# Loading and splitting the attention weights of one stage inside the stage before it

**Trace summary.** The page is one execution under the profiler, slowest core; times in us unless marked ns, Lnnn a source line. Parts: engine busy times, 40 slices in busy tenths (PEclk is TensorE's granted clock), DMA queues, the critical chain, the costliest instruction groups (busy, mean ns, idle before and its releaser), DMA issues.

```text
span 3285.6 us, 38515 instructions
## 1 busy us (share of the span) xinstructions
PE 2416.6 (74%) x12378; PEld 1999.7 (61%) x12378; DVE 2309.6 (70%) x4028; ACT 1791.0 (55%) x3425; POOL 851.5 (26%) x2430
## 2 busy tenths in 40 slices
PE   3244454632555579999999996489999469999998
PEld 2133343421443567788887875378778358888887
DVE  7878989898499766777776766567777745445443
ACT  3659889899199415555555552156666234333332
POOL 1025545456035212223232220123223210000000
PEclk7677686866765699999999995589999779999999
DMA  4000000000025115444444420132222054223232
GB/s 180 16 1 0 0 0 1 0 0 1 15 107 198 61 51 151 121 141 121 141 124 135 128 91 9 46 77 59 58 53 64 17 192 156 91 98 117 94 109 67
DMA packets 93988, 253.82 MB, mean 77 GB/s; under 512 B 17692, under 2 KB 18972, under 8 KB 86628
## 3 DMA queue, kind: packets, MB, share of 16 engines
q1 hardware_dynamic: 91236, 243.00, 23.8%
q0 software_dynamic: 2560, 8.42, 0.7%
HBM read 162.20 MB, written 22.05 MB: 56 GB/s over the span
## 4 chain that ended last, share of the span: by engine, by line
PE 56%; DVE 26%; ACT 9%; issue 3%; POOL 3%; DMA 2%; SPq 1%; POOLq 0%; DVEq 0%; ACTq 0%; PEldq 0%
PE ps L92 14%; PE ps L94 13%; PE ps L93 13%; ACT b_junk L805 5%; DVE b_junk L1291 5%; DVE c_junks L1450 4%; PE ps L2223 3%; PE ps L2062 3%; PE ps L2041 2%; PE ps L2365 2%; DVE g_pT_lo L1779 1%; PE ps L2213 1%; PE ps L2214 1%; DVE ln_stats L1131 1%; DVE b_top L1277 1%
## 5 line engine op out<-in xcount | busy, mean ns | idle before, releaser
L805 ACT ACTIVATE b_junk<-b_z,b_tk 128x2048 int8<-128x2048 f32 x260 | 516.7, 1995 | 28.7 <-POOLq L565 25.2
L1291 DVE TENSOR_SCALAR_CACHE_REDUCE b_junk<-b_z,b_tk 128x2048 int8<-128x2048 f32 x156 | 360.4, 2342 | 42.4 <-POOL b_tk L581 41.9
L630 POOL TENSOR_SCALAR e_p<-e_p,e_st 128x512 f32<-128x512 f32 x256 | 172.9, 697 | 555.9 <-DVE e_st L1579 555.9
L949 ACT ACTIVATE e_p<-ps,e_st 128x512 f32<-128x512 f32 x256 | 173.9, 686 | 144.5 <-DVE e_st L1568 144.4
L2062 PE MATMUL ps<-b_tout,xT_hi 128*128 128x512 f32 x256 | 128.1, 500 | 139.3 <-DVE xT_lo L1307 139.3
L664 POOL TENSOR_SCALAR g_p<-g_p,g_st 128x128 f32<-128x128 f32 (+3 forms) x256 | 131.6, 534 | 312.2 <-DVE g_st L1760 312.2
L1574 DVE TENSOR_TENSOR e_pT_lo<-ps,e_pT_hi 128x512 fp32r<-128x512 f32 x256 | 173.9, 680 | 46.9 <-ACT e_pT_hi L955 43.0
L579 POOL TENSOR_SCALAR b_tk<-b_tk 128x1 f32<-128x1 f32 x364 | 121.3, 333 | 221.4 <-ACT b_junk L805 178.4
L1098 ACT ACTIVATE h_sg<-ps 128x512 f32<-128x512 f32 (+1 forms) x80 | 44.3, 553 | 242.0 <-PE ps L94 241.9
L1049 ACT ACTIVATE g_p<-ps,g_st 128x128 f32<-128x128 f32 (+3 forms) x256 | 131.6, 526 | 80.7 <-DVE g_st L1755 80.7
L1871 DVE TENSOR_TENSOR h_h<-ps,h_sg 128x512 f32<-128x512 f32 (+1 forms) x80 | 50.9, 636 | 171.7 <-ACT h_sg L1098 171.5
(11 more groups left out here) (463 smaller groups left out, 8262.9 us busy)
## 6 DMA issues: line engine op xcount, KB each, us to landing
h_w<-in_l_blob SPq DMA_DIRECT2D x80, 512.0 KB, 3.7
e_g<-e_g_kept SPq DMA_DIRECT2D x32, 1024.0 KB, 6.1
e_qkw<-e_qkw_kept SPq DMA_DIRECT2D x32, 640.0 KB, 4.3
h_w<-in_l_blob SPq DMA_DIRECT2D x80, 256.0 KB
e_xs<-e_q_hi SPq DMA_DIRECT2D x128, 128.0 KB, 2.3
w_blob<-in_l_heads SPq DMA_DIRECT2D x8, 1728.0 KB, 9.7
e_g_kept<-w_g SPq DMA_DIRECT2D x8, 1024.0 KB, 6.1
e_xs<-e_k_hi SPq DMA_DIRECT2D x64, 128.0 KB, 2.3
```

The source lines that it names most:

```text
L630: pool.tensor_scalar(p, p, e_st[:, h % 2, 8 + t:9 + t], 1.0, ALU.mult, ALU.mult).then_inc(sem("e_scaled"), 1)
L805: act.activation(b_junk[:, g, :], b_z[:, i % 2, g, :], ACT.Sign, bias=cand[:, g:g + 1], scale=-1.0 if g == 1 else 1.0, accum_out=cnt[:, g: ...
L949: act.activation(e_p[:, h % 2, t, :], ps[:, (h * TB + t) % 3, :], ACT.Exp, bias=e_st[:, h % 2, t:t + 1], accum_out=e_st[:, h % 2, 4 + t:5 ...
L1291: dve.tensor_scalar(b_junk[:, g, :], b_z[:, i % 2, g, :], cand[:, g:g + 1], 0.0, ALU.is_ge, ALU.add, accum_out=cnt[:, g:g + 1])\
```

**Timings so far.**

| what | us |
|---|---|
| median of 3 runs | 3283.62 |
| lowest and highest of the 3 | 3281.08, 3283.78 |
| the profiled execution: its own time | 3287.32 |
| its span, from first to last instruction | 3285.6 |

**Computes.**

```
# sixth: a gated, routed low-rank update (8 experts)
x_diff = (x_ - select_mean_diff) / norm(...)
score = (select_weight @ x_diff)**2 summed; gate = sigmoid(slope * (score - center))
x = x + tanh(g_ffn[2]) * ((1 - top) * x_ + top * (bias + degen @ (upd @ (x_ - debias))))
# seventh: causal attention with 16 heads of 32, keys and values from ctx_512 (4, 512, 128)
qp = q @ Wq.T;  kv = ctx_512 @ Wkv_expand.T;  k, v = split(kv)
out = softmax(causal(qh @ kh.T / sqrt(32))) @ vh
x = x + tanh(g_xattn[3]) * (out @ Wout.T)
```

**Change tried.**

- The weights of stage g, its stacked tensors, its zeros, its mask and `g_ctxT` get memory of their own ("FG"), below both stages, and `g_w` becomes a tensor of its own.
- SyncE no longer waits for the end of stage f before it sends Wq: it goes right behind the six transfers of stage f.
- ScalarE makes the high part of one weight at the start of each of the first three turns of stage f. VectorE makes the low part of one at the start of the second, third and fourth turn. The next weight is sent when the one before is used.
- GpSimd writes mask and zeros in stage f, behind its first `ln_rstd`; its loop over the other three is written out.
- At the start of stage g ScalarE still makes the two small bf16 tiles, and VectorE waits for them before it signals that the weights are ready.

```
+        m = mem("FG")
+        g_w = m("g_w", [P, C, D])[:, :, :]
+        g_wq_hi, g_wq_lo = m("g_wq_hi", [P, C, D], F32R), m("g_wq_lo", [P, C, D], F32R)
...
         # SyncE
-                sp.wait_ge(sem("stage_done"), 24)
                 for n, src in enumerate(("l3_wqT", "l3_woT", "l3_wkvT")):
-                    sp.wait_ge(sem("g_raw_used"), n)
+                    if n:
+                        sp.wait_ge(sem("g_raw_used"), n)
                     sp.dma_start(g_w if n < 2 else ..., inp[src]).then_inc(sem("g_in"), 16)
         # GpSimd
-                with pool.Fori(0, B) as i:
-                    norm_pool(pool, "f", i)
-                end_stage(pool, 5)
-            if stages > 6:
+                norm_pool(pool, "f", 0)
                 k(pool.memset(g_mask[:, :], 0.0))
                 pool.affine_select(out=g_mask[:, :], ...).then_inc(sem("g_mask"), 1)
                 for v in (*g_vs, ...g_q3, g_k3):
                     k(pool.memset(v.bitcast(F32), 0.0))
                 pool.sem_inc(sem("zeros"), 4)
+                for i in range(1, B):
+                    norm_pool(pool, "f", i)
+                end_stage(pool, 5)
         # ScalarE, in stage f
+                def g_weight_scalar(n):
+                    act.wait_ge(sem("g_in"), 16 * (n + 1))
+                    act.activation((g_wq_hi, g_wo_hi)[n][:, :, :], g_w, ACT.Copy).then_inc(sem("weights_hi"), 1)
                 for i in range(B):
+                    if i < 3:
+                        g_weight_scalar(i)
                     act.wait_ge(sem("f_z"), i + 1)
                     act.activation(f_g[:, 1, :, :], f_g[:, 0, :, :], ACT.Exp, scale=-1.0).then_inc(sem("f_e"), 1)
         # VectorE, in stage f
+                def g_weight_vector(n):
+                    dve.wait_ge(sem("weights_hi"), HI_BEFORE["g"] + n + 1)
+                    dve.tensor_tensor(low[:, :, :], g_w, high[:, :, :].bitcast(F32), ALU.subtract).then_inc(sem("g_raw_used"), 1)
                 for i in range(B):
+                    if i:
+                        g_weight_vector(i - 1)
                     f_gate_vector(i)
         # VectorE, in stage g
-                for n, (dst, hi) in enumerate(((g_wq_lo, g_wq_hi), (g_wo_lo, g_wo_hi))):
-                    ...
                 dve.wait_ge(sem("weights_hi"), HI_BEFORE["g"] + 5)
-                dve.tensor_tensor(g_wkv_lo[:, :], ...).then_inc(sem("weights"), 1)
+                dve.wait_ge(sem("g_raw_used"), 3)
+                dve.sem_inc(sem("weights"), 1)
```

More of the change, by code:

```diff
@@ L291, in program @@
         e_g_kept = nc.dram_tensor("e_g_kept", (E_HEADS // 2, P, 2, 2 * D), F32, kind="Internal").ap()
+        m = mem("FG")
+        g_w = m("g_w", [P, C, D])[:, :, :]
+        g_wq_hi, g_wq_lo = m("g_wq_hi", [P, C, D], F32R), m("g_wq_lo", [P, C, D], F32R)
+        g_wo_hi, g_wo_lo = m("g_wo_hi", [P, C, D], F32R), m("g_wo_lo", [P, C, D], F32R)
+        g_wkv_hi, g_wkv_lo = m("g_wkv_hi", [P, 2 * D], F32R), m("g_wkv_lo", [P, 2 * D], F32R)
+        g_ctxT = m("g_ctxT", [P, 2, S])
+        g_q3, g_k3 = m("g_q3", [P, 2, 4, S], F32R), m("g_k3", [P, 2, 4, S], F32R)
+        g_v_hi, g_v_lo = m("g_v_hi", [P, TB, 4, G_V], F32R), m("g_v_lo", [P, TB, 4, G_V], F32R)
+        g_mask = m("g_mask", [P, P])
         m = mem("F")
@@ L312, in program @@
         g_p = m("g_p", [P, 2, G_P])
[L313 to L316, removed]
         g_ctx_hi, g_ctx_lo = m("g_ctx_hi", [P, 2, S], F32R), m("g_ctx_lo", [P, 2, S], F32R)
@@ L319, in program @@
         g_k_hi, g_k_lo = m("g_k_hi", [P, S], F32R), m("g_k_lo", [P, S], F32R)
-        g_q3, g_k3 = m("g_q3", [P, 2, 4, S], F32R), m("g_k3", [P, 2, 4, S], F32R)
-        g_v_hi, g_v_lo = m("g_v_hi", [P, TB, 4, G_V], F32R), m("g_v_lo", [P, TB, 4, G_V], F32R)
         g_pT_hi, g_pT_lo = m("g_pT_hi", [P, G_P], F32R), m("g_pT_lo", [P, G_P], F32R)
         g_oT_hi, g_oT_lo = m("g_oT_hi", [P, 2, S], F32R), m("g_oT_lo", [P, 2, S], F32R)
-        g_mask = m("g_mask", [P, P])
         g_mask_b, g_ident_b = m("g_mask_b", [P, P], mybir.dt.bfloat16), m("g_ident_b", [P, P], mybir.dt.bfloat16)
         g_st = m("g_st", [P, 2, 12])
-        g_w = g_p[:, :, :].rearrange("p a n -> p (a n)")[:, 0:C * D].rearrange("p (c n) -> p c n", c=C)
         g_vs = [v[:, :, :, :].rearrange("p t h d -> p t (h d)") for v in (g_v_hi, g_v_lo)]
         stack["G"].close()
+        stack["FG"].close()
         m = mem("H")
@@ L658, in _ @@
                 pool.sem_inc(sem("zeros"), 4)
+                for i in range(1, B):
+                    norm_pool(pool, "f", i)
+                end_stage(pool, 5)
+            if stages > 6:
                 def g_scale_pool(n):
@@ L1001, in _ @@
                 f_squares_scalar(0)
+                def g_weight_scalar(n):
+                    act.wait_ge(sem("g_in"), 16 * (n + 1))
+                    if n < 2:
+                        act.activation((g_wq_hi, g_wo_hi)[n][:, :, :], g_w, ACT.Copy).then_inc(sem("weights_hi"), 1)
+                    else:
+                        act.activation(g_wkv_hi[:, :], g_w[:, 0:2, :].rearrange("p a n -> p (a n)"), ACT.Copy).then_inc(sem("weights_hi"), 1)
                 for i in range(B):
+                    if i < 3:
+                        g_weight_scalar(i)
                     act.wait_ge(sem("f_z"), i + 1)
@@ L1012, in _ @@
             if stages > 6:
[L1013 to L1017, removed]
                 act.wait_ge(sem("g_mask"), 1)
@@ L1697, in _ @@
                 k(dve.tensor_copy(f_const[:, :], ps[:, 5, 0:F_N]))
+                def g_weight_vector(n):
+                    dve.wait_ge(sem("weights_hi"), HI_BEFORE["g"] + n + 1)
+                    if n < 2:
+                        low, high = ((g_wq_lo, g_wq_hi), (g_wo_lo, g_wo_hi))[n]
+                        dve.tensor_tensor(low[:, :, :], g_w, high[:, :, :].bitcast(F32), ALU.subtract).then_inc(sem("g_raw_used"), 1)
+                    else:
+                        dve.tensor_tensor(g_wkv_lo[:, :], g_w[:, 0:2, :].rearrange("p a n -> p (a n)"), g_wkv_hi[:, :].bitcast(F32), ALU.subtract)\
+                            .then_inc(sem("g_raw_used"), 1)
                 for i in range(B):
+                    if i:
+                        g_weight_vector(i - 1)
                     f_gate_vector(i)
@@ L1716, in _ @@
             if stages > 6:
-                for n, (dst, hi) in enumerate(((g_wq_lo, g_wq_hi), (g_wo_lo, g_wo_hi))):
-                    dve.wait_ge(sem("weights_hi"), HI_BEFORE["g"] + n + 1)
-                    dve.tensor_tensor(dst[:, :, :], g_w, hi[:, :, :].bitcast(F32), ALU.subtract).then_inc(sem("g_raw_used"), 1)
                 dve.wait_ge(sem("weights_hi"), HI_BEFORE["g"] + 5)
-                dve.tensor_tensor(g_wkv_lo[:, :], g_w[:, 0:2, :].rearrange("p a n -> p (a n)"), g_wkv_hi[:, :].bitcast(F32), ALU.subtract)\
-                    .then_inc(sem("weights"), 1)
+                dve.wait_ge(sem("g_raw_used"), 3)
+                dve.sem_inc(sem("weights"), 1)
                 def g_ctx_vector(i):
```

**Effect.** Run time went down by 0.63%.

| what | before | after |
|---|---|---|
| median of 4 runs, us | 3282.35 | 3260.43 |
| lowest, highest | 3277.53, 3283.78 | 3257.01, 3262.75 |
| span of the profiled execution | 3285.6 | 3261.0 |

The ratio is 0.9937, 95% interval 0.9922 to 0.9952: 21 us faster, between 16 and 26 (the two medians differ by 21.9). The median before is now of four runs, the three that the forecast started from and one of 3277.53 us. The forecast was 3260.6, in 3256 to 3266.

A forecast was written before the change was run, and what follows sets the result against it. The bound was pure latency: 24.60 us between stages f and g, three rounds of transfer, copy and subtraction without overlap. -24.0 + 1.0 = -23.0 us, so 3283.6 - 23.0 = 3260.6 us, range 3256 to 3266.

The forecast's parts named there:

- The gain: Opening of stage g: `ln_stats` starts at 2100.16 instead of 2124.17, 24.0 us less.
- a new wait: Opening of stage g: mask and zeros, had they stayed there, would become the next wait, ending at 2111.04.
- The memsets beside `f_xn`: Stage f, first turn: one GpSimd memset holds up the third `f_xn`, 1.0 us more after 0.59 us of slack.
- the rival of 2.7 us: Stage f: both large memsets get between the `f_xn`, 2.7 us more, time 3262.3 us; chance 0.18.
- Costs of nothing: Stage f: Wq's transfer, ScalarE's copies and VectorE's subtractions fit into idle time and add nothing.
- The subtractions: Stage f, turns two to four: VectorE's 2.30 us subtraction hides in its 3.63 us wait for TensorE's products; nothing added.
- 1.33 us to spare: Stage f, turns two to four: room claimed to be left in VectorE's 3.63 us wait after a 2.30 us subtraction.
- The exponential: Stage f, turns two and three: ScalarE's weight copy ends before it is due, margin 2.4 us, nothing added.
- The slower rival: Stage f: a late weight holds ScalarE; costs begin at a transfer over 7.2 us, 3290 us at the edge; chance 0.03.
- The clock: Stage g's opening: TensorE's clock may rise at other moments, 3264.1 or 3256.6 us; not expected; chance 0.07.
- the clock's gain: Stage g: if the clock is already high from 2150 on, about 8 us of matmuls take half, 4 us less.

The follow-up runs named there:

- e3_zeros_alone: Changed kernel with the weights sent and split at the start of stage g as before; only mask, zeros and memory layout stay changed: 3287.08 us, ratio 1.0005.
- e9_late_zeros_alone: Kernel before plus the new memory, with mask and zeros in stage f held until the four `f_xn` are done; weights in stage g: 3282.71 us, ratio 0.9999.
- e2_zeros_back: Changed kernel with mask and zeros back at the start of stage g, weights still in stage f: 3263.34 us, ratio 0.9939.
- e7_two_inputs: Changed kernel with the first turn's four `f_xn` as scalar_tensor_tensor with two large inputs, zeros still beside them: 3254.20 us, ratio 0.9919.
- e4_subtract_twice: Changed kernel with VectorE doing each of the three subtractions twice in stage f: 3260.31 us, ratio 0.9928.
- e5_wout_sent_twice: Changed kernel with SyncE sending Wout once more ahead of the real transfer, so it arrives about 4.9 us later: 3261.36 us, ratio 0.9939.
- e6_wout_sent_thrice: Changed kernel with SyncE sending Wout twice more ahead of the real transfer, 9.7 us later: 3269.84 us, ratio 0.9962.

**Why the prediction was right.**

*The gain.* This is what the forecast rested on, and it is shown: -24.0 predicted, -23.92 measured in the two profiles; the gap was 0.72 us in six others with the weights in stage f and the zeros out of stage g, and with the weights put back (e3_zeros_alone, e9_late_zeros_alone) gap and time were those of before. `ln_stats` starts 0.72 us after the last row of X (0.5 to 0.6 forecast). That holding mask and zeros back would leave a new wait was shown by e2_zeros_back.

*The memsets beside `f_xn`: the mis-sized term.* I took one memset, 1.0 us; both got in and it was 2.52 (the four took 5.05 - 1.92 = 3.13 more, less the 0.59 of slack). This was the rival of 2.7 us, to which I gave 0.18. The rows had a hint of it: the four memsets fill nearly without a pause, so when one has ended the next is at hand. In the trace it did go in ahead of the next `f_xn`, and a memset was paid for twice, 1.57 and 1.56 us; that it must win each time is not shown. A tensor-scalar instruction is held (2.11 us, and 3.56 us for 128x4), one with two inputs is not (`g_wq_lo` 2.29 us beside memsets and `g_wo_lo` 2.29 without, and 2.77 us for the four `f_xn` of e7_two_inputs). The Trainium skill's rule on the shared ports (SBUF — State Buffer, "SBUF: two separate sides") says both, for an instruction in a two-port mode and for one with two inputs beside a GpSimd instruction that reads nothing, and the trace agrees.

*The number: luck in part.* The sum with the measured term would be -21.5, from 3283.6 to 3262.1 us, 1.7 us above what was timed. That the forecast came within 0.2 us is two errors that nearly cancel: it took 1.5 us too little for the memsets, and started from a median before of 3283.62, which is 3282.35 with the fourth run. Both sums lie inside the range of the runs (3257.01 to 3262.75), so the times can't tell them apart.

*Costs of nothing.* The subtractions: right, the wait shrank to 1.43 us in turns two and three (in the fourth TensorE was at the higher clock, and there was none); but "1.33 us to spare" was the slack to the first `f_a`, and the deadline is the second (e4_subtract_twice). The exponential: margin 2.68 us where 2.4 were worked out, and behind it more slack, since VectorE wants the result later (e5_wout_sent_twice, e6_wout_sent_thrice). The slower rival's mechanism is real and its threshold was too early. A stall of 0.50 us in turn two, between two dependent VectorE instructions, L1663 and L1668, accounts for the 0.31. It is there in every profile with the weights in stage f except e4_subtract_twice, and in none without them, so it comes with the weights' work; what in it is the cause stays open.

*The clock.* I looked for it in the opening of stage g, where it came out as forecast: 1.00 for the first queries, then 0.50, then 0.81, some 25 us earlier than in the earlier trace rows. Busy time by stretch of the changed kernel there (columns as in the earlier trace rows):
```profile
2108.80:2112.90 4.10, 3.61 (x27) 3.50 (x28) 0.92 (x3) 0.77 (x2) 0.00 (x0) 1.00 0.44 108
2124.50:2134.50 10.00, 8.25 (x36) 6.68 (x35) 5.51 (x13) 5.76 (x19) 4.10 (x8) 0.50 0.41 100
2134.50:2144.50 10.00, 10.00 (x58) 8.54 (x58) 6.63 (x15) 5.48 (x17) 2.05 (x4) 0.81 0.18 44
```
It moved in stage f instead, which I had read as one level from its mean of 0.53, and so the stage was 3.3 us shorter in the two profiles and not about 1.0 longer. The price of a rise there, 7 us, is more than the 4 us that I gave the clock's gain.

**What to carry to other kernels.**

Preparation that stands alone between two stages is worth all of its time when it is laid under waits of the stage before, if its memory is its own; ask of each added instruction not how long the next wait is but which later wait still absorbs it. Work moved to an idle engine is not free while it can hold up another engine's short instructions on the path: here a wait until these were done took 2.45 us off the path, and the trace shows no cost of it. And before a difference of two profiles is explained, a second profile of the unchanged kernel tells how much of it is there anyway.

**What the runs showed of the hardware.**

- A write-only memset on GpSimd holds up a VectorE instruction of the tensor-scalar kind, large or small: 128x512 from 0.54 to 2.11 us, 128x4 from 0.17 to 3.56 us. Two memsets back to back held up two of them in a row (four took 5.05 us in place of 1.92). An affine select beside the two-input kind is itself slower, 0.63 us against 0.29 in the opening of stage g before.
- TensorE's granted clock rises in different turns of stage f in three executions of the same program; a turn of 28.3 us becomes 21.3 to 21.8.
